# State-space scan: other steps for the turn of B, the last step-size product and the add of the forward y

**Trace summary.** The page is one execution under the profiler, slowest core; times in us unless marked ns, Lnnn a source line. Parts: engine busy times, 40 slices in busy tenths (PEclk is TensorE's granted clock), DMA queues, the critical chain, the costliest instruction groups (busy, mean ns, idle before and its releaser), DMA issues. The chain is left out here.

```text
span 9287.9 us, 125207 instructions
## 1 busy us (share of the span) xinstructions
PE 8112.6 (87%) x33788; PEld 3688.5 (40%) x33788; DVE 7674.7 (83%) x6133; ACT 6519.7 (70%) x11656; POOL 5482.7 (59%) x3094
## 2 busy tenths in 40 slices
PE   8997699999999999999999977788699997877777
PEld 2332344444444444444444432233244443222222
DVE  7887599999999999999999978767399997986545
ACT  2221699999999999999999975111499997012444
POOL 1322599999999999999999960000398995000000
PEclk9999899999999999999999989899799998887777
DMA  1232456655655656656565679110355655110000
GB/s 49 79 80 76 103 145 149 148 147 144 150 149 140 155 144 147 152 144 151 147 149 144 149 169 232 37 46 18 84 144 143 150 148 142 32 48 18 14 16 19
DMA packets 377954, 1046.04 MB, mean 113 GB/s; under 512 B 90652, under 2 KB 93884, under 8 KB 372746
## 3 DMA queue, kind: packets, MB, share of 16 engines
q1 hardware_dynamic: 367884, 977.54, 42.5%
q0 software_dynamic: 8672, 58.64, 2.4%
q10 hardware_dynamic: 896, 4.72, 0.2%
HBM read 815.13 MB, written 225.53 MB: 112 GB/s over the span
## 5 line engine op out<-in xcount | busy, mean ns | idle before, releaser
L682 POOL TENSOR_TENSOR scan_hc<-scan_h,scan_crep 128x1024 f32<-128x1024 f32 x1920 | 4515.3, 2374 | 107.4 <-DVE scan_h L640 93.1
L640 DVE TENSOR_TENSOR_SCAN scan_h<-scan_dA,scan_carry,scan_ps_b 128x1024 f32<-128x1024 f32 x1536 | 3517.8, 2334 | 247.9 <-PE scan_ps_b L348 110.1
L531 ACT ACTIVATE scan_outer<-scan_duT,scan_bT 128x192 f32<-128x192 f32 x6452 | 2459.5, 465 | 0.1
L485 ACT ACTIVATE scan_dA<-scan_drep,scan_rates 128x1024 f32<-128x1024 f32 x1928 | 2236.0, 1160 | 56.3 <-DVE scan_h L640 44.6
L356 PE MATMUL scan_ps_y<-scan_hc,scan_sel 128*64 128x512 f32 x7720 | 2103.0, 624 | 0.0
L348 PEld LDWEIGHTS scan_ps_b<-scan_ident,scan_outer 128*128 128x128 f32 x9632 | 1055.9, 142 | 837.8 <-issue 430.8
L348 PE MATMUL scan_ps_b<-scan_ident,scan_outer 128*128 128x128 f32 x9632 | 1323.6, 281 | 65.1 <-DVE scan_h L640 42.6
L632 DVE TENSOR_TENSOR scan_ps_b<-scan_ps_b,scan_brep 128x1024 f32<-128x1024 f32 x720 | 875.1, 1215 | 203.8 <-PE scan_ps_b L348 202.5
L640 DVE TENSOR_TENSOR_SCAN scan_h<-scan_dA,scan_ps_b 128x1024 f32<-128x1024 f32 x384 | 858.0, 2274 | 101.9 <-PE scan_ps_b L348 96.5
L973 POOL COPY front_xct<-front_xcn 96x512 f32 (+1 forms) x80 | 228.0, 2921 | 1134.5 <-ACT front_xcn L1105 1134.5
L348 PEld LDWEIGHTS scan_ps_b<-scan_ident,scan_duT 128*128 128x128 f32 x5760 | 638.8, 142 | 479.2 <-DVE scan_h L640 255.5
(11 more groups left out here) (224 smaller groups left out, 8323.9 us busy)
## 6 DMA issues: line engine op xcount, KB each, us to landing
scan_crep<-scratch_c SPq DMA_DIRECT2D x1296, 256.0 KB, 4.3
scan_drep<-scratch_delta SPq DMA_DIRECT2D x492, 256.0 KB, 7.8
scan_brep<-scratch_b SPq DMA_DIRECT2D x488, 256.0 KB, 5.2
scratch_y<-scan_ysb SPq DMA_DIRECT2D x164, 384.0 KB, 4.4
scan_xu<-scratch_xc SPq DMA_DIRECT2D x84, 512.0 KB, 8.9
scratch_delta<-scan_ex SPq DMA_DIRECT2D x84, 512.0 KB, 5.6
scan_ysb<-scratch_y SPq DMA_DIRECT2D x80, 384.0 KB, 10.7
scan_xu<-scratch_xc SPq DMA_DIRECT2D x168, 128.0 KB, 9.2
```

Source lines behind the costliest of these rows:

```text
L485: act.activation(dA[:, i % ARING, :], drep[parity][g][:, :], ACT.Exp, scale=rates[parity][:, col:col + 1]).then_inc(exp_done, 1)
L531: last = act.activation(outer[(parity + p) % 2][:, blk, :, n, :], duT[parity][:, blk, :, 0, :], ACT.Copy, scale=bT[parity][:, blk, col:col ...
L640: dve.tensor_tensor_scan(h[:, i % HRING, step], dA[:, i % ARING, step], ps_b[:, i % 2, step], start, ALU.mult, ALU.add).then_inc(scan_done, 1)
L682: pool.tensor_tensor(hc[:, i % CRING, :], h[:, i % HRING, :], crep[slot(pair)][:, :], ALU.mult).then_inc(prod_done, 1)
```

**Starting point.**

- median of 3 runs: 9277.35 us
- the profiled execution: time, span: 9289.41 us, 9287.9 us
- busy in the span: TensorE, VectorE, ScalarE, GpSimd: 87%, 83%, 70%, 59%
- one chunk, 3482.50 to 3551.90 us: its length: 69.40 us
- busy in it: TensorE, VectorE, ScalarE, GpSimd: 66.26, 65.49, 68.03, 64.50 us
- granted clock of TensorE, share of time with DMA, in it: 0.98, 0.57

**Task.**

```python
x_dbl = jnp.einsum('bkdl,kcd->bkcl', xs, xproj_w)
dt, Bmat, Cmat = jnp.split(x_dbl, [R, R + N], axis=2)
delta = jax.nn.softplus(jnp.einsum('bkrl,kdr->bkdl', dt, dtproj_w) + dtproj_b[None, :, :, None])
A = -jnp.exp(A_logs)

def step(h, t):
    u_t, d_t, b_t, c_t = t
    h = jnp.exp(d_t[..., None] * A) * h + (d_t * u_t)[..., None] * b_t[:, :, None, :]
    return (h, jnp.einsum('bkdn,bkn->bkd', h, c_t))
...
_, ys = jax.lax.scan(step, h0, (tm(xs), tm(delta), tm(Bmat), tm(Cmat)))
out_y = jnp.moveaxis(ys, 0, -1) + Ds[None, :, :, None] * xs
inv_y = out_y[:, 2:4, :, ::-1]
y = out_y[:, 0] + inv_y[:, 0] + unT(out_y[:, 1]) + unT(inv_y[:, 1])
```

**Patch.** The turn of B moves from step 0 of a chunk to step 23 of the chunk before, so it becomes the last of the eleven fillings, and one more turn of B stands ahead of the loop. The third step-size product moves from step 22 to step 21. The forward y is loaded as soon as the y store of the chunk before has landed, and its three groups are added at steps 15, 19 and 22 instead of all at step 21. The waits are counted anew for the other order.

```diff
-B_AT = 0
+B_AT = 23
 DUT_AT = (1, 3, 6, 8)
 DELTA_AT = (11, 13, 16)
-X_AT = (18, 20, 22)
-YFWD_AT = 21
+X_AT = (18, 20, 21)
+YFWD_AT = (15, 19, 22)
...
                     sp.wait_ge(y_evacuated, U * 3 + 3)
                     store_y(*before)
+                    if d:
+                        sp.wait_ge(y_stored, U * 32 + 48)
+                        load_yfwd(*now)
                     products(7)
...
                     load_b16(second[1], second[2])
-                    if d:
-                        sp.wait_ge(y_stored, U * 32 + 48)
-                        load_yfwd(*now)
                     products(13)
...
-                def add_yfwd(reverse):
-
-                    pe.wait_ge(yfwd_loaded, reverse * 32 + 32)
-                    for g in range(DG):
-                        pe.matmul(ps_y[:, g, :], ident[:, :], ysb[:, g, :], start=False, stop=False, skip_group_check=True)
+                def add_yfwd(reverse, g):
+
+                    if g == 0:
+                        pe.wait_ge(yfwd_loaded, reverse * 32 + 32)
+                    pe.matmul(ps_y[:, g, :], ident[:, :], ysb[:, g, :], start=False, stop=False, skip_group_check=True)
...
                         if i == B_AT:
-                            pe.wait_ge(b16_loaded, U * 16 + 32)
-                            wait_alone(pe, aux_drained, at, mark)
+                            pe.wait_ge(b16_loaded, U * 16 + 48)
+                            wait_alone(pe, aux_drained, at + 10, mark)
                             turn_b()
...
-                        if d and i == YFWD_AT:
-                            add_yfwd(V + c if BC else V)
+                        if d and i in YFWD_AT:
+                            add_yfwd(V + c if BC else V, YFWD_AT.index(i))
...
-                        if i == B_AT + 1:
-                            drain_b(at + 1, 1 - parity)
+                        if i == (B_AT + 1) % STEPS:
+                            drain_b(at, 1 - parity)
```

More of the change, by code:

```diff
@@ L57, in scan_phase @@
     OUTS = NBLK * QN
-    AUX0 = 20
+    AUX0 = 21
     PREP0 = 4
@@ L253, in multiplied @@
                         sp.wait_ge(mul_done, U * (MUL_PAIRS * DG) + (pair - SP_PAIRS + 1) * DG)
-                    sp.wait_ge(aux_drained, at)
+                    sp.wait_ge(aux_drained, U * AUX + (AUX0 - 1))
                     load_dt(*third)
@@ L270, in turn @@
                     load_rates(od, 1 - i)
-                    sp.wait_ge(aux_drained, at + 5)
+                    sp.wait_ge(aux_drained, at + 4)
                     load_xc(second[0], second[2])
                     load_b16(second[1], second[2])
-                    if d:
-                        sp.wait_ge(y_stored, U * 32 + 48)
-                        load_yfwd(*now)
                     products(13)
@@ L282, in turn @@
                     load_b(5, 1 - i, q, t0)
-                    sp.wait_ge(aux_drained, at + 8)
+                    sp.wait_ge(aux_drained, at + 7)
                     store_delta(i)
@@ L429, in _ @@
                             step_sum(1, k)
+                pe.wait_ge(b16_loaded, 32)
+                pe.wait_ge(aux_drained, 20)
+                turn_b()
                 def unit(U, V, d, parity, c):
@@ L453, in unit @@
                                 pe.wait_ge(prep_step, U * 2 + PREP0)
-                            pe.wait_ge(aux_drained, at + (1 + k))
+                            pe.wait_ge(aux_drained, at + k)
                             turn_du(k)
@@ L457, in unit @@
                             k = DELTA_AT.index(i)
-                            pe.wait_ge(aux_drained, at + (5 + k))
+                            pe.wait_ge(aux_drained, at + (4 + k))
                             step_sum(U + 2, k)
@@ L463, in unit @@
                                 pe.wait_ge(dt_loaded, U * 96 + 384)
-                            pe.wait_ge(aux_drained, at + (8 + k))
+                            pe.wait_ge(aux_drained, at + (7 + k))
                             step_product(k)
-                        if d and i == YFWD_AT:
-                            add_yfwd(V + c if BC else V)
+                        if d and i in YFWD_AT:
+                            add_yfwd(V + c if BC else V, YFWD_AT.index(i))
                 chunks(pe, unit)
@@ L586, in unit @@
                             drain_y(k, U * STEPS + (LAST[k] + 1 + YLAG + DG - STEPS))
-                        if i == B_AT + 1:
-                            drain_b(at + 1, 1 - parity)
+                        if i == (B_AT + 1) % STEPS:
+                            drain_b(at, 1 - parity)
                         if i - 1 in DUT_AT:
-                            drain_du(at + 2, DUT_AT.index(i - 1), 1 - parity)
+                            drain_du(at + 1, DUT_AT.index(i - 1), 1 - parity)
                         if i - 1 in DELTA_AT:
-                            drain_delta(at + 5, DELTA_AT.index(i - 1))
+                            drain_delta(at + 4, DELTA_AT.index(i - 1))
                         if i - 1 in X_AT:
@@ L596, in unit @@
                                 act.wait_ge(dt_loaded, U * 96 + 384)
-                            soft_in(at + 8, k)
+                            soft_in(at + 7, k)
                         n0 = (i + OUT_LEAD) * (SP_PAIRS * OUTS) // STEPS
@@ L605, in unit @@
                             if p == SP_PAIRS and k0 == 0:
-                                act.wait_ge(aux_drained, at + 5)
+                                act.wait_ge(aux_drained, at + 4)
                             outer_part(p % SP_PAIRS, parity if p < SP_PAIRS else 1 - parity, k0, k1)
@@ L609, in unit @@
                         if i in SOFT_AT:
-                            soft_step(SOFT_AT.index(i), U * AUX + (AUX0 - 3), U + 2, (U * 2 + PREP0, U * 48 + 96))
+                            soft_step(SOFT_AT.index(i), U * AUX + (AUX0 - 4), U + 2, (U * 2 + PREP0, U * 48 + 96))
                 chunks(act, unit)
@@ L685, in unit @@
                         if i == DU_AT:
-                            make_du(U + 2, U * AUX + (AUX0 + 8))
+                            make_du(U + 2, U * AUX + (AUX0 + 7))
                 chunks(pool, unit)
```

**Forecast.** No engine rests in the scan chunks, so a loop of ScalarE (step 18 to 8), then TensorE (to step 16) was taken as the bound. 12 + 44 - 36 = 20 us off gave 9257 us, range 9190 to 9300.

**After the run.** The kernel needs nearly the same time, 0.32% more.

The changed kernel took 9309.51 us (median of 7 runs, 9307.17 to 9316.04) against 9283.32 us before on the same chip: 1.0032 times as long, 95% interval 1.002 to 1.0043. A second measurement on another chip gave 9301.9 against 9280.72 us, 1.0020, interval 1.001 to 1.0029. It is slower by 21 to 26 us, and both intervals lie above 1.

A forecast was written before the change was run, and what follows sets the result against it.

The forecast's parts named there:

- The wait for B removed at step 1 brings little: Scan chunks, TensorE's step 1: wait for B's drain goes, step 8 waits longer; 0.1 to 0.2 us per chunk, about 12 us off.
- The turn of B lies off the loop that sets the pace: Scan chunks: loop runs ScalarE from step 18 to step 8, then TensorE until step 16; the turn of B is outside it.
- Moving the product and spreading the adds saves the 1.10 us that ScalarE waits: 40 reverse chunks: ScalarE's wait for the third step-size product, behind six matmuls of forward y at step 21, goes; 44 us off.
- The add at step 15 costs 0.9 us in each reverse chunk: First third of the adds stands inside TensorE's part of the loop, 36 us back; adds at 19 and 22 should fit.
- The rival: products at steps 20 and 21 wait for ScalarE's drain: Reverse chunks: the 1.1 us wait merely moves there, step 15's 0.9 us stays; 9313 us; slower by over 0.2% given 0.18.

**Why the prediction was wrong.**

The prediction said 9257 us, in a range of 9190 to 9300, and faster. The kernel got slower, from 9283.32 to 9309.51 us.

The main cause of the slowdown is the move of the turn of B to a chunk's last step. With the third product alone moved, the kernel took 9267.37 us (0.9984 of before, interval 0.9975 to 0.9993). With the turn of B moved as well it took 9302.31 us (1.0025, interval 1.0016 to 1.0034). The two ran on different chips, each beside the kernel before, and nothing but the turn of B and the counts of waits that go with it is changed between them. In one trace of each the scan stages differ by 28.1 us (5642.6 and 5670.7 us), 21.6 of them in the first layer.

The largest piece of these 28 us is at the turn of the outer loop in the first layer, where TensorE goes from the eighth chunk of one iteration to the first of the next. TensorE's branch to the top of that loop takes 3.3 to 4.0 us in every trace, and the matmuls still queued must cover it. The kernel before had 3.8 us of them. The eight transposes of B last 0.67 us in all, and with them last in the chunk 2.1 us are queued: TensorE stands idle for 1.7 to 2.4 us in each of the seven turns, and VectorE waits up to 3.4 us. Not every gap there costs: with the third product alone moved TensorE is idle for 1.0 to 1.6 us and VectorE waits no more than 1.1, and the first chunk behind the turn is 68.54 us long, shorter than the 69.80 us of before. With the turn of B moved as well it is 70.63 us long; seven times these 2.09 us are 14.6 us. The gap and the low clock behind it both have a part in this. Behind some waits the granted clock falls to about half for 3 to 4 us, and the matmuls in that time take nearly twice as long; that is called a slow passage here. In the second trace of the changed kernel the chunk behind the turn is 70.11 us long at the four turns without a slow passage and 71.10 at the three with one.

The second piece is the one wait of 1.70 us at step 8, which stands in place of waits of 1.31 us at step 1 and 1.10 us at step 8. When a slow passage comes behind it (in one case a granted clock of 0.53 for 3.66 us), a forward chunk is 70.3 us long instead of 68.7; behind the old wait at step 1 such a passage made it 69.4. The second to fourth forward chunks of each iteration cost 5.5 us more with the turn of B moved than without, and in chunks without a slow passage the difference is nothing (68.71 and 68.69 us).

What can be had back by placing B first behind the branch was measured: the idle time at one turn fell from 2.06 to 0.48 us and the chunk behind the turn from 71.09 and 70.54 to 68.90 us, while the slow passages moved to the chunks after it. Net the first scan stage became 8.7 us shorter in the mean of two traces each, and the time fell from 1.0032 and 1.0020 to 1.0014 and 1.0012 of before. So the place of B ahead of the branch is about half of the slowdown. Of the 9.3 us that the first layer still takes over the kernel before, forward chunks 2 to 4 with their slow passages make up more than all: 11.1 and 9.1 us over, against 6.3 us gained behind the turns.

The Trainium skill, page "Runtime: NRT & Kernel Launch", section "Instruction fetch mechanics", says that a taken branch whose target lies outside the window of instructions that the sequencer holds forces a fetch of the target before execution can go on. The traces agree in this: the same line's branch takes 3.3 to 4.0 us where the loop body holds four unrolled chunks and 0.2 us where it holds two, and the inner loops' branches, over two chunks, take 0.2 us too. That the time is the fetch of instructions is not shown by a run here; that it is a cost which queued work can cover is.

Point by point:

- *The wait for B removed at step 1 brings little, because ScalarE sets the pace there.* Right in mechanism. The waits of 1.31 us for B and 1.10 us for du became one of 1.70 us for du. In the third forward chunk VectorE gained 1.05 us at steps 3 and 5 and lost 1.14 us at steps 10 to 13. The size was wrong: 12 us were still counted as a gain, and forward chunks 2 to 4 without a slow passage stayed as they were (68.71, now 68.69 and 68.70 us). Their means got longer, from 68.94 to 69.08 and 69.38 us, by the slow passages behind the new wait.
- *The turn of B lies off the loop that sets the pace.* This step failed: the move cost 28.1 us of scan stages. The step was read from chunks inside the loops, and the turn of the outer loop, where the work queued before the branch matters, was not looked at. The trace of the kernel before had it: a branch record of 3.46 us with no idle time behind it, because 3.8 us of matmuls were queued.
- *Moving the product and spreading the adds saves the 1.10 us that ScalarE waits, 44 us.* The wait went, but the term was mis-sized. The product moved alone saved 13 us, all of it in the second layer by one trace of each kernel (1158.9 to 1145.1 us; first layer 4495.9 to 4497.5). In the first layer VectorE lost in place of ScalarE: 2.27 us at the end of the reverse chunk that was read, where it had waited 0.95 and 0.74. The chunks behind the loop turn gained 8.8 us there, and the reverse chunks lost 6.0.
- *The add at step 15 costs 0.9 us in each reverse chunk, 36 us, and the later adds fit in.* The 0.9 us stood where it was expected: step 18 lasts 5.02 instead of 4.11 us. But it is no special price of step 15. With the adds at steps 19, 20 and 22 step 18 gained 0.90 us and steps 22 and 23 lost 0.90. This fits a TensorE that is behind from step 8 to the end of a reverse chunk, so that a third of the adds costs the same at step 15 as at the later steps that were tried. Spreading the adds, given the rest of the change, was worth nothing that can be measured: 5670.7 us of scan stages without it, 5670.8 and 5674.1 with it.
- *The rival: products at steps 20 and 21 wait for ScalarE's drain.* Named as the strongest way to slower, and refuted. That wait is 0.2 us a time, and the kernel with these two products neighbours and nothing else changed is faster than before. The time came out slower for a reason that the prediction did not name.
- *The clock.* The prediction has no term for it. Slow passages are as many as before: between 1000 and 5600 us 60 of 6164 adds of y took over 0.8 us in the trace of before, and 60 and 62 in the two of the changed kernel. But they stand elsewhere, behind the loop turn and behind step 8, and there each costs a forward chunk 1.0 to 1.6 us where it had cost 0.7.

What stays open: 6.6 of the 28 us are in the second layer, where a reverse chunk got 0.93 us longer (71.35 to 72.28 us), and 2.4 us are in the very first chunk of the first layer; no experiment was made for either. That a slow passage costs more because TensorE sets the pace from step 8 on is argued from where the waits are, and not tested. How many slow passages there are varies from trace to trace (6 and 10 in forward chunks 2 to 4 of two traces of the changed kernel), so single terms of a few us are no firmer than that.

**What to carry to other kernels.**

The last instructions before the back branch of a long loop are cover for that branch. Before moving work there, look at the branch's record, at how much queued work it runs under, and count what is left of it; the price shows only in the iterations that take the long branch, so read one of those and not a typical one. A removed wait is worth nothing while a later wait of the same engine is set by the pace of another: here TensorE's wait of 1.31 us at step 1 went, its wait at step 8 grew from 1.10 to 1.70 us, and VectorE gained 1.05 us and lost 1.14. Two short waits that become one long one are not the same even where their sum shrinks, if the clock falls behind it where the engine has no slack. And one group of work that moves inside a stretch in which its engine is the bound may cost the same at each step of it, as the adds of y did at the steps tried.

**What the runs showed of the hardware.**

- The same compare-and-branch of TensorE took 3.3 to 4.0 us at all seven turns of the long loop in each of the eight traces, and 0.21 or 0.22 us at the turns of the short one. The inner loops' branches in the first layer took 0.21 to 0.24 us. The branches of the other engines at the same line took 0.04 to 0.06 us in the first layer as well.
- While the branch runs, matmuls that were issued before it go on; 14 to 16 started during it. With 3.8 us queued TensorE had no idle time (0.3 us at one turn of seven), with 3.6 us 0.5 to 1.1, with 2.8 us 1.0 to 1.6, with 2.1 us 1.7 to 2.4.
- The granted clock was 0.53 for 3.62 us behind the gap of 2.06 us. It doesn't follow each such gap: slow matmuls came behind 7 of the 7 loop-turn gaps in one trace of the changed kernel and behind 3 of 7 in the other, and behind the 1.70 us waits in forward chunks 2 to 4 and reverse chunk 1 in 7 and 12 of 32 cases. In the first turn of the outer loop forward chunk 2 of the changed kernel, without it, is 68.7 us long, and forward chunk 4, with it, 70.3.
